# A recommender tower on one core: a tenth one-hot feature in two blocks, and overlapped halves at the end

## The chip, the cores and the metric

One core of one Trainium2 chip. The engines are PE (TensorE, matrix products and transposes), DVE (VectorE), ACT (ScalarE), POOL (GpSimd) and SP (SyncE, which here only issues DMAs). The metric is the device time of one execution in microseconds (us). Lower is better.

## The reference

2048 samples. Each has a dense vector of 128 numbers and 26 ids; each id picks a row of 128 numbers out of its own table (1000, 1250, 12500 or 125000 rows). The 27 vectors of a sample are multiplied with one another; the 351 products above the diagonal go, with the dense vector twice, through three layers.

```python
e = jnp.stack([tbl_0[ids[:, 0]], ..., tbl_25[ids[:, 25]]], axis=1)
combined = jnp.concatenate([dense_features[:, None, :], sparse_features], axis=1)
interactions = jnp.einsum('bfd,bgd->bfg', combined, combined)
iu, ju = jnp.triu_indices(F, k=1)            # F = 27
z = jnp.concatenate([dense_features, interactions[:, iu, ju]], axis=1)
h = jnp.concatenate([z, r_dense_features], axis=1)
h = jnp.maximum(h @ W_top1 + b_top1, 0.0)    # 607 -> 512
h = jnp.maximum(h @ W_top2 + b_top2, 0.0)    # 512 -> 256
y = h @ W_top3                               # 256 -> 1
```

## The kernel before

The batch runs in 8 blocks (n = 0 to 7) of 256 samples; a block has two halves, j = 0 and 1, of 128. There is no scheduler: each engine has its program written out, and semaphores tie them together. PE, ACT, DVE and SP have the blocks as a hardware loop, POOL has them unrolled.

**Features by gather.** 17 features (`ROW_FEATS`, five groups `ROW_BANKS` of 4, 4, 4, 4 and 1) are fetched by POOL, one indirect DMA for each feature and half (L378): 34 in a block, 272 in all. POOL fills `rows[:, j]` for the next block once PE has transposed the old rows (`x_done`). PE transposes a group into `bank_x` (`transpose_rows`, L399), ACT copies it to `XT` (L582), and DVE does so for groups 1 and 3 of half 1 (L725).

**Features by one-hot.** Nine features with 1000 rows (`ONEHOT_FEATS`) are looked up by products. Their tables lie in SBUF as 125 partitions by 8 rows, split into a high and a low part (ACT L567, DVE L691). For each of the 8 rows DVE compares the ids with the row's number (L707, 72 comparisons in a block, in a ring of 16 buffers), and PE multiplies with the high and the low table (L434, L435). 16 of the comparisons are made ahead, in the block before. ACT copies two features at a time to `XT` (L574).

**The pairs.** `interactions(n, j)` (L417) multiplies each sample's 27 vectors with each other, 256 small products for two groups of 64 samples; DVE copies the results from PSUM (L719, `g_evac`), SP writes them to DRAM (L293), and reads them back turned, pair by pair, in 12 DMAs (L250).

**The layers** run a block late: in the body of block n PE does `layer1`, `layer2` and `layer3` of block n-1, with split operands. Each sits in a `pe.If(n > 0)`. The order on PE in a block is: lookups of features 0 to 8 with the transposes of half 0 after every second one, layer 1, pairs of half 0, layer 2, transposes of half 1, layer 3, pairs of half 1.

**The end.** The last block has no block behind it. Each of its halves is written on its own (`write_last`, L302), read back (L250), and put through the layers with plain f32 products (`last_layers`, L506 to L526), half 0 and then half 1.

**The start.** In block 0 the tables arrive one by one through four staging buffers, and the casts of the weights (`ITEMS` after the tables) stand in ACT's and DVE's programs between the copies that block 0's pairs need.

## Time and profile before

| | |
|---|---|
| median of 3 runs | 383.08 us (382.5 to 383.36) |
| profiled execution, its time | 382.46 us |
| its span | 380.7 us |
| PE busy | 322.6 us (85%) |
| POOL busy | 263.9 us (69%), 283 instructions |
| DVE busy | 243.3 us (64%) |
| ACT busy | 107.4 us (28%) |
| mean granted clock of PE | 0.964 |

The span goes from the first to the last instruction; the other 1.8 us of the execution lie around it. A share of busy time is a mean over the start, the loop and the end, which have different limits. POOL's gathers show as some 0.95 us of work with 0.3 us of issue between two of them, so the engine is taken though 69% reads like slack.

### The profile page before, as it was taken

Reading aid. Unit: us, or ns where it says so; the run is one execution under the profiler, and the core shown is the slowest. Engines: PE = TensorE matmul, PEld = TensorE weight load, DVE = VectorE, ACT = ScalarE, POOL = GpSimd, SP = SyncE. Lnnn points to the kernel's source line nnn. Section 1 sums busy time; section 2 is a strip of 40 time slices with the busy share of each in tenths; the row PEclk is TensorE's granted clock in tenths of the full one; section 3 lists DMA queues with packets and bytes.
Section 4 is the critical chain, followed back from the end, with each engine's and each line's share of the span. In section 5 each row is a group of like instructions: output and inputs, shape, how many; then the busy total and the mean of one; then the engine's idle time right before and its main releaser. Section 6 shows DMA issues by size and latency. Waiting matters only on the chain.

```text
span 380.7 us, 14654 instructions
## 1 busy us (share of the span) xinstructions
PE 322.6 (85%) x6156; PEld 296.2 (78%) x6156; DVE 243.3 (64%) x670; ACT 107.4 (28%) x231; POOL 263.9 (69%) x283
## 2 busy tenths in 40 slices
PE   0756676999899989999899989997999789997177
PEld 0755456999799978998799969995999669985166
DVE  2989783984589377948496649845793739732000
ACT  2444420242223422242133122422225112422001
POOL 6777777777777777777777777777777777772020
PEclk9999966999999999999999999999999989999779
DMA  7999623452245324452436225622444234222120
GB/s 184 264 244 294 206 61 103 127 159 85 70 156 145 113 63 151 101 164 66 143 90 178 55 86 149 173 70 64 156 129 128 67 106 121 59 55 74 17 69 2
DMA packets 31535, 45.16 MB, mean 119 GB/s; under 512 B 19477, under 2 KB 21181, under 8 KB 31522
## 3 DMA queue, kind: packets, MB, share of 16 engines
q1 hardware_dynamic: 22150, 27.02, 23.8%
q0 software_dynamic: 8832, 17.90, 18.4%
q8 instruction: 7, 0.11, 0.1%
q10 hardware_dynamic: 540, 0.06, 0.1%
q14 instruction: 6, 0.05, 0.0%
HBM read 37.88 MB, written 7.09 MB: 118 GB/s over the span
## 4 chain that ended last, share of the span: by engine, by line
PE 56%; POOL 14%; issue 8%; DMA 7%; DVE 7%; SPq 3%; ACT 2%; ACTq 1%; DVEq 0%
POOL rows L378 14%; PE bank_oh L434 14%; PE bank_oh L435 13%; PE bank_c L417 10%; PE bank_x L399 6%; DVE onehot L707 5%; PE bank_m L442 3%; PE bank_m L443 3%; PE bank_m L446 3%; DMA stage<-tbl_dram 3%; SPq L250 2%; DVE tab_low L691 2%; PE bank_m L492 2%; DMA prods_last_dram<-stage 2%; DMA ids_b<-ids_onehot_dram 1%
## 5 line engine op out<-in xcount | busy, mean ns | idle before, releaser
L378 POOL DMA_INDIRECT rows<-tbl_dram,idx x272 | 260.7, 958 | 83.8 <-issue 79.5
L707 DVE TENSOR_SCALAR onehot<-ids_b,row_id 125x256 fp32r<-125x256 int32 x576 | 180.3, 389 | 10.2 <-DMA ids_b<-ids_onehot_dram 5.7
L434 PE MATMUL bank_oh<-onehot,tab_high 125*128 125x256 f32 x576 | 150.3, 298 | 22.7 <-DVE tab_low L691 11.4
L435 PE MATMUL bank_oh<-onehot,tab_low 125*128 125x256 f32 x576 | 143.0, 285 | 0.0
L434 PEld LDWEIGHTS bank_oh<-onehot,tab_high 125*128 125x128 f32 x576 | 111.6, 194 | 29.9 <-issue 15.2
L435 PEld LDWEIGHTS bank_oh<-onehot,tab_low 125*128 125x128 f32 x576 | 111.9, 194 | 0.0
L417 PE MATMUL bank_c<-XT 128*27 128x27 f32 x4096 | 54.7, 197 | 15.9 <-ACT XT L582 6.9
L417 PEld LDWEIGHTS bank_c<-XT 128*27 128x27 f32 x4096 | 46.6, 108 | 24.8 <-issue 21.9
L574 ACT COPY XT<-bank_oh 128x256 f32<-128x256 f32 (+1 forms) x80 | 31.6, 482 | 92.0 <-PE bank_oh L435 91.9
L399 PE MATMUL bank_x<-ident,rows 128*128 128x128 f32 x272 | 44.3, 283 | 6.6 <-DMA rows<-tbl_dram,idx 5.3
L719 DVE COPY stage<-bank_c 128x432 f32<-128x432 f32 x32 | 19.3, 605 | 39.7 <-PE bank_c L417 36.0
L582 ACT COPY XT<-bank_x 128x512 f32<-128x512 f32 (+1 forms) x64 | 39.8, 622 | 6.8 <-PE bank_x L399 6.8
L399 PEld LDWEIGHTS bank_x<-ident,rows 128*128 128x128 f32 x272 | 32.3, 144 | 11.4 <-issue 7.4
L744 DVE SCALAR_TENSOR_TENSOR h_low<-bank_m,h_high 128x512 fp32r<-128x512 f32 x14 | 9.7, 692 | 43.9 <-ACT h_high L602 43.9
L442 PE MATMUL bank_m<-zt_high,w_high 126*128 126x256 f32 (+1 forms) x84 | 23.8, 284 | 0.0
L443 PE MATMUL bank_m<-zt_high,w_low 126*128 126x256 f32 (+1 forms) x84 | 23.8, 283 | 0.0
L446 PE MATMUL bank_m<-zt_low,w_high 126*128 126x256 f32 (+1 forms) x84 | 23.7, 282 | 0.0
L608 ACT ACTIVATE stage<-bank_m,b_sb 128x256 f32<-128x256 f32 x14 | 5.9, 470 | 43.3 <-PE bank_m L446 43.3
L602 ACT ACTIVATE h_high<-bank_m 128x512 fp32r<-128x512 f32 x14 | 8.4, 597 | 29.4 <-PE bank_m L446 29.4
L442 PE MATMUL bank_m<-h_high,w_high 128*128 128x256 f32 x56 | 16.2, 290 | 0.0
L725 DVE COPY XT<-bank_x 128x512 f32<-128x512 f32 x16 | 10.9, 681 | 8.3 <-PE bank_x L399 8.3
L446 PEld LDWEIGHTS bank_m<-zt_low,w_high 126*128 126x128 f32 (+1 forms) x84 | 16.1, 191 | 0.0
(55 smaller groups left out, 243.5 us busy)
## 6 DMA issues: line engine op xcount, KB each, us to landing
prods_dram<-stage SPq DMA_DIRECT2D x7, 864.0 KB
rows<-tbl_dram,idx POOLq DMA_INDIRECT x272
ids_b<-ids_onehot_dram SPq DMA_DIRECT2D x8, 512.0 KB, 3.8
stage<-tbl_dram SPq DMA_DIRECT2D x9, 448.0 KB
ids_b<-ids_onehot_dram SPq DMA_DIRECT2D x8, 384.0 KB, 4.4
ids_b<-ids_onehot_dram SPq DMA_DIRECT2D x8, 256.0 KB, 3.7
stage<-prods_dram SPq DMA_DIRECT2D x56, 31.5 KB
xd_raw<-dense_t_dram SPq DMA_DIRECT2D x8, 128.0 KB, 2.3
```

The source lines that it names most:

```text
L378: nc.gpsimd.indirect_dma_start(out=rows[:, j, at, :], out_offset=None, in_=tables[ROW_FEATS[at] - 1], in_offset=bass.IndirectOffsetOnAxis( ...
L399: last = nc.tensor.transpose(bank_x[(XB * j + g) % 2][:, i * SUB:(i + 1) * SUB], rows[:, j, at, :], ident[:, :])
L417: last = nc.tensor.matmul(bank_c[h][32 * s:32 * s + FEATS, q * FEATS:(q + 1) * FEATS], x, x, start=True, stop=True, tile_position=(0, 32 * s))
L434: nc.tensor.matmul(out, tab_high[0:KROWS, at, :], moving, start=(k == 0), stop=False)
L435: last = nc.tensor.matmul(out, tab_low[0:KROWS, at, :], moving, start=False, stop=(k == KTS[t] - 1))
L442: nc.tensor.matmul(out, w_h, a_h, start=first, stop=False)
L443: nc.tensor.matmul(out, w_l, a_h, start=False, stop=False)
L446: return nc.tensor.matmul(out, w_h, a_l, start=False, stop=last)
L574: last = nc.scalar.copy(xt_feat[j][:, :, OH_BASE + t0:OH_BASE + t1], src[:, j * SUB:(j + 1) * SUB, :])
L582: nc.scalar.copy(xt_feat[j][:, :, 1 + ROW_AT[g]:1 + ROW_AT[g + 1]], src).then_inc(x_evac_act, 1)
L707: nc.vector.tensor_scalar(onehot[0:KROWS, at % OH_RING, :], ids_b[0:KROWS, t, :], row_id[KTS[t]][0:KROWS, k:k + 1], None, ALU.is_equal).th ...
L719: nc.vector.tensor_copy(dst, src).then_inc(g_evac, 1)
```

## The change

- **A tenth one-hot feature in blocks 2 and 3.** Feature 24 (1250 rows, group 4 of `ROW_BANKS`, alone in it) is no longer gathered in these blocks. POOL leaves out its four gathers. Its table is loaded (640 KB in two halves, `EXTRA_A` and `EXTRA_B`) and split; DVE makes 10 more comparisons (`make_extra`), PE does 20 more products (`lookup_extra`), and ACT copies it with the ninth feature.
- **PE's order.** Transposes of group 3, half 0, stand behind the ninth lookup in every block, and there and ahead of layer 3 an If with an Else picks the form with nine or ten.
- **The start.** The casts of the three weights stand behind block 0's copies; the first ids are loaded by ACT's queue, one feature alone.
- **The end.** SP writes half 0 before it stores y of the block before, and half 1 before any of its own reads; the reads go over SP, POOL and ACT; half 0's relus are DVE's; layer 1 goes by operand over four banks, and each 128 outputs have a semaphore of their own. W2 is loaded a second time, into `ids_b`, for these layers.

Three places, in the order of the programs. First ACT in block 0: `w1_high` and `w2_high` are the weights' casts, `bank_oh` and `bank_x` feed the copies to `XT`. Before:

```order
L567 CAST tab_high<-stage 125x1024 [waits stage_in0]
L567 CAST w1_high<-w1_raw 128x512 [waits dense_w_sum,w_in0]
L574 COPY XT<-bank_oh1 128x128x2 [waits onehot_used]
...
L582 COPY XT<-bank_x1 128x128x4 [waits x_done]
L567 CAST w1_high<-w1_raw 128x1536 [waits w_in1]
L574 COPY XT<-bank_oh0 128x128 [waits onehot_used]
...
L582 COPY XT<-bank_x0 128x128 [waits x_done]
L567 CAST w2_high<-w2_raw 128x1024 [waits w_in2]
L582 COPY XT<-bank_x1 128x128x4 [waits x_done]
```

The same place of the changed kernel:

```order
L631 CAST tab_high<-stage 125x640 [waits extra_in0]
L643 COPY XT<-bank_oh1 128x128x2 [waits onehot_used]
...
L661 CAST xd_high<-xd_raw 128x256
L643 COPY XT<-bank_oh0 128x128 [waits onehot_used]
...
L650 COPY XT<-bank_x1 128x128x4 [waits x_done]
L650 COPY XT<-bank_x0 128x128 [waits x_done]
L650 COPY XT<-bank_x1 128x128x4 [waits x_done]
L631 CAST w1_high<-w1_raw 128x512 [waits dense_w_sum,w_in0]
L631 CAST w1_high<-w1_raw 128x1536 [waits w_in1]
```

The copies of half 0 moved ahead of the weights' casts; the cast of the tenth table's first half stands ahead of them.

Second PE in its loop, from the end of the eighth lookup (into `bank_oh1`) to layer 1 (into `bank_m0`). Before:

```order
L393 REGISTER_ALU [waits rows_ready0_3]
L399 MATMUL bank_x1<-ident,rows 128x128 [waits x_evac_act]
L399 MATMUL bank_x1<-ident,rows 128x128 x3
L426 REGISTER_ALU
L432 REGISTER_ALU [waits split_low,oh_evac]
L434 MATMUL bank_oh0<-onehot,tab_high 128x256 [waits onehot_made]
...
L391 ISA
L393 REGISTER_ALU [waits rows_ready0_4]
L399 MATMUL bank_x0<-ident,rows 128x128 [waits x_evac_act]
L537 COMPARE_AND_BRANCH
L442 MATMUL bank_m0<-xd_high,w1_high 128x256 [waits xd_low_ready,xd_high_ready,split_low]
```

The changed kernel, from the end of the ninth lookup on:

```order
L592 COMPARE_AND_BRANCH
L437 REGISTER_ALU [waits rows_ready0_3]
L443 MATMUL bank_x1<-ident,rows 128x128 [waits x_evac_act]
...
L495 MATMUL bank_oh0<-onehot,tab_high 128x256 [waits extra_made]
...
L592 UNCONDITIONAL_BRANCH
...
L437 REGISTER_ALU [waits rows_ready0_4]
L443 MATMUL bank_x0<-ident,rows 128x128 [waits x_evac_act]
L595 UNCONDITIONAL_BRANCH
L598 COMPARE_AND_BRANCH
L502 MATMUL bank_m0<-xd_high,w1_high 128x256 [waits xd_low_ready,xd_high_ready,split_low]
```

The four transposes into `bank_x1` moved behind the ninth lookup, and two bodies stand where one did.

Third SP after its loop. Before:

```order
L250 DMA stage<-prods_dram 112x1x64 x4
L307 DMA y_dram<-stage 1x256 [waits y_copied]
L302 DMA prods_last_dram<-stage 128x864 [waits g_evac,z_low_ready]
L250 DMA stage<-prods_last_dram 126x1x32 [waits g_last_out0]
L250 DMA stage<-prods_last_dram 126x1x32 x7
L250 DMA stage<-prods_last_dram 112x1x32 x4
L302 DMA prods_last_dram<-stage 128x864 [waits g_evac]
L250 DMA stage<-prods_last_dram 126x1x32 [waits g_last_out1]
L250 DMA stage<-prods_last_dram 126x1x32 x3
```

The changed kernel:

```order
L307 DMA ids_b<-W2_dram 128x2x256 [waits onehot_made]
L307 DMA ids_b<-W2_dram 128x2x256
L325 DMA prods_last_dram<-stage 128x864 [waits g_evac]
L271 DMA stage<-prods_last_dram 126x1x32 [waits g_last_out0,z_low_ready]
L271 DMA stage<-prods_last_dram 126x1x32 x7
L329 DMA y_dram<-stage 1x256 [waits y_copied]
L325 DMA prods_last_dram<-stage 128x864 [waits g_evac]
L271 DMA stage<-prods_last_dram 126x1x32 [waits g_last_out1]
L271 DMA stage<-prods_last_dram 126x1x32 x3
L271 DMA stage<-prods_last_dram 112x1x32
```

The write of half 0 moved ahead of the store of y, and between it and the write of half 1 stand 8 reads where 12 stood.

The diff, cut to its core:

```diff
-ORDER = [0] + ROW_FEATS + ONEHOT_FEATS
+ORDER = [0] + ROW_FEATS + ONEHOT_FEATS[8:] + ONEHOT_FEATS[:8]
...
+FIRST_TEN, LAST_TEN = 2, 3
+EXTRA = ROW_FEATS[-1]
+EXTRA_K = 10
...
-OH_PARTS = [(0, 2), (2, 5), (5, N_OH)]
+OH_PARTS = [(0, 1), (1, 2), (2, 5), (5, N_OH + 1)]
...
+        w2_raw = ids_b[:, 0:4, :].bitcast(F32)
...
-        bank_last = [bank_m, bank_c]
+        bank_last = bank_m + bank_oh
...
+            sp.wait_ge(split_low, N_OH - 3)
+            load_item(W_DENSE)
+            sp.wait_ge(split_low, N_OH - 2)
+            load_item(EXTRA_A)
+            load_item(W_PAIRS)
+            sp.wait_ge(split_low, N_OH - 1)
+            load_item(W_2)
...
+            turn_products(BLOCKS - 2)
+            sp.wait_ge(onehot_made, BLOCKS * OH_ALL)
+            load_w2(w2_raw, w2_again)
+            write_last(0)
             sp.wait_ge(z_low_ready, BLOCKS)
-            write_last(0)
-            read_products(sp, flat_last[0], zt_last[0], range(3), z_last_in[0])
+            sp.wait_ge(g_last_out[0], 16)
+            for t in range(2):
+                read_products(sp, flat_last[0], zt_last[0], t, range(COLS), z_last_in[0])
...
+            store_y(BLOCKS - 2)
             write_last(1)
-            read_products(sp, flat_last[1], zt_last[1], (0,), z_last_in[1])
+            sp.wait_ge(g_last_out[1], 16)
+            read_products(sp, flat_last[1], zt_last[1], 0, range(COLS), z_last_in[1])
+            read_products(sp, flat_last[1], zt_last[1], 2, (0,), z_last_in[1])
...
-                for g in range(XB):
+                for g in range(XB - 1 if is_ten(n) else XB):
...
+            read_products(pool, flat_last[0], zt_last[0], 2, range(COLS), z_last_in[0])
             pool.wait_ge(g_last_out[1], 16)
-            read_products(pool, flat_last[1], zt_last[1], (2,), z_last_in[1])
+            read_products(pool, flat_last[1], zt_last[1], 1, range(COLS), z_last_in[1])
...
+                pe.wait_ge(split_low, ITEMS)
+                out = bank_oh[(OB - 1) % 2][:, 0:BLOCK]
+                for k in range(EXTRA_K):
+                    at = OH_ALL + k
+                    if k % OH_CHUNK == 0:
+                        pe.wait_ge(extra_made, n * EXTRA_K + min(k + OH_CHUNK, EXTRA_K))
+                    moving = onehot[0:KROWS, at % OH_RING, :]
+                    nc.tensor.matmul(out, tab_high[0:KROWS, at, :], moving, start=(k == 0), stop=False)
+                    last = nc.tensor.matmul(out, tab_low[0:KROWS, at, :], moving,
+                                            start=False, stop=(k == EXTRA_K - 1))
+                last.then_inc(extra_used, 1)
...
+                outs = [b[:, 0:SUB] for b in bank_last]
+                for m, out in enumerate(outs):
+                    nc.tensor.matmul(out, w1_raw[:, 0, m * P:(m + 1) * P], xd_last[j], start=True, stop=False)
+                for t, size in enumerate(Z_SIZE):
+                    pe.wait_ge(z_last_in[j][t], 16 * COLS)
+                    for m, out in enumerate(outs):
+                        last = nc.tensor.matmul(out, w1_raw[0:size, t + 1, m * P:(m + 1) * P],
+                                                zt_last[j][0:size, t, :], start=False, stop=(t == 2))
+                        if t == 2:
+                            last.then_inc(l1_last, 1)
...
-                    if t % 2 and t // 2 < XB:
+                    if t in (1, 3, 5):
                         transpose_rows(n, 0, t // 2)
-                for g in range(N_OH // 2, XB):
-                    transpose_rows(n, 0, g)
+                with pe.If((n >= FIRST_TEN) & (n <= LAST_TEN)):
+                    transpose_rows(n, 0, 3, groups=2)
+                    lookup_extra(n)
+                with pe.Else():
+                    transpose_rows(n, 0, 3)
+                    transpose_rows(n, 0, 4)
...
+                transpose_rows(n, 1, 2)
+                with pe.If((n >= FIRST_TEN) & (n <= LAST_TEN)):
+                    transpose_rows(n, 1, 3, groups=2)
                     layer3(n)
-                for g in range(4, XB):
-                    transpose_rows(n, 1, g)
+                with pe.Else():
+                    transpose_rows(n, 1, 3)
+                    with pe.If(n > 0):
+                        layer3(n)
+                    transpose_rows(n, 1, 4)
...
+            round_item(EXTRA_A)
+            lookups_to_xt(0, 3)
+            round_dense(0)
+            lookups_to_xt(0, 4)
+            rows_to_xt(0, 0, 3)
+            rows_to_xt(0, 0, 4)
             rows_to_xt(0, 1, 0)
-            round_dense(0)
+            for i in (W_DENSE, W_PAIRS, W_2):
+                round_item(i)
+            rows_to_xt(0, 1, 2)
+            rows_to_xt(0, 1, 4)
+            round_item(EXTRA_B)
...
+            read_products(act, flat_last[1], zt_last[1], 2, (1, 2, 3), z_last_in[1])
+            act.wait_ge(y_out, 16 * BLOCKS)
+            copy_last(0)
+            for m in (0, 2):
+                act.wait_ge(l1_last, HID1 // P + m + 1)
+                nc.scalar.activation(h1_last[1][:, m, :], bank_last[m][:, 0:SUB],
+                                     ACT.Relu).then_inc(h1_last_ready[m], 1)
+            act.wait_ge(l2_last, 3)
+            nc.scalar.activation(h2_last[1][:, 0, :], bank_x[0][:, 0:SUB], ACT.Relu,
+                                 bias=b2_sb[:, 0:1]).then_inc(h2_last_ready[0], 1)
+            copy_last(1)
...
+            def make_extra(n):
+                for k in range(EXTRA_K):
+                    at = OH_ALL + k
+                    if chunks_until(at - OH_RING + 1) > chunks_until(at - OH_RING):
+                        dve.wait_ge(onehot_used, n * OH_CHUNKS + chunks_until(at - OH_RING + 1))
+                    nc.vector.tensor_scalar(onehot[0:KROWS, at % OH_RING, :], ids_b[0:KROWS, N_OH, :],
+                                            row_id[EXTRA_K][0:KROWS, k:k + 1], None,
+                                            ALU.is_equal).then_inc(extra_made, 1)
...
+            def steps(n, ten, extras, more=True):
                 make_onehots(n, AHEAD, OH_ALL)
+                if ten:
+                    make_extra(n)
+                else:
+                    dve.sem_inc(extra_made, EXTRA_K)
...
+            remainder(EXTRA_A)
+            add_dense_w()
+            make_onehots(1, 0, AHEAD // 2)
+            dve.wait_ge(split_low, N_OH)
+            dve.wait_ge(dense_w_sum, 1)
+            g_from_psum(0, 0, 0)
+            remainder(W_DENSE)
+            remainder(W_PAIRS)
+            g_from_psum(0, 0, 1)
+            rows_to_xt(0, 1, 1)
+            remainder(W_2)
+            rows_to_xt(0, 1, 3)
+            dense_low(0)
+            remainder(EXTRA_B)
...
+            for m in range(HID1 // P):
+                relu_last_1(0, m)
+            for m in range(HID2 // P):
+                relu_last_2(0, m)
+            for m in (1, 3):
+                relu_last_1(1, m)
+            relu_last_2(1, 1)
```

## Rows read from the trace of the kernel before

**Rows 1.** The page: busy time of the engines, and the chain that ended last.
```profile
PE 322.6 (85%) x6156; PEld 296.2 (78%) x6156; DVE 243.3 (64%) x670; ACT 107.4 (28%) x231; POOL 263.9 (69%) x283
PE 56%; POOL 14%; issue 8%; DMA 7%; DVE 7%; SPq 3%; ACT 2%; ACTq 1%; DVEq 0%
```

**Rows 2.** The waits: who for whom: us in total, times, longest.
```profile
PE bank_x L399 <- DMA rows<-tbl_dram,idx: 5.3, 3, 2.4
```

**Rows 3.** Groups of instructions by line: count, busy us, mean ns, idle before.
```profile
L378 POOL DMA_INDIRECT rows<-tbl_dram,idx x272 | 260.7, 958 | 83.8 <-issue 79.5 <-PE bank_x L399 3.0 <-DMA idx<-idx_rows_dram 1.3
```

**Rows 4.** Timeline of PE (start, us, what): blocks' first products, the last pairs.
```profile
64.23 0.57 PE L434 MATMUL bank_oh<-onehot,tab_high 125*128 125x256 f32 x1 [0.45 <-issue]
...
105.30 0.38 PE L434 MATMUL bank_oh<-onehot,tab_high 125*128 125x256 f32 x1 [0.43 <-issue]
...
185.74 0.38 PE L434 MATMUL bank_oh<-onehot,tab_high 125*128 125x256 f32 x1 [0.43 <-issue]
...
226.20 0.38 PE L434 MATMUL bank_oh<-onehot,tab_high 125*128 125x256 f32 x1 [0.43 <-issue]
...
349.32 2.38 PE L417 MATMUL bank_c<-XT 128*27 128x27 f32 x256 [0.77 <-ACT XT L582]
```

**Rows 5.** Timeline of DVE, block 2: its one-hots, what follows them.
```profile
106.54 17.37 DVE L707 TENSOR_SCALAR onehot<-ids_b,row_id 125x256 fp32r<-125x256 int32 x56 [0.40 <-PE bank_oh L435]
```

**Rows 6.** Timeline of PE, block 3, features 7 and 8, transposes between; block 0's skip.
```profile
162.63 0.28 PE L435 MATMUL bank_oh<-onehot,tab_low 125*128 125x256 f32 x1
162.75 0.60 PE L399 MATMUL bank_x<-ident,rows 128*128 128x128 f32 x4
163.10 0.36 PE L434 MATMUL bank_oh<-onehot,tab_high 125*128 125x256 f32 x1
...
164.20 0.39 PE L434 MATMUL bank_oh<-onehot,tab_high 125*128 125x256 f32 x1
...
53.15 0.40 PE L417 MATMUL bank_c<-XT 128*27 128x27 f32 x13 [1.90 <-issue]
53.48 3.11 PE L399 MATMUL bank_x<-ident,rows 128*128 128x128 f32 x13
58.82 3.03 PE L417 MATMUL bank_c<-XT 128*27 128x27 f32 x195 [2.24 <-DVE XT L725]
```

**Rows 7.** Timeline of all engines: the fifth table, and around block 0's pairs.
```profile
24.05 1.22 DVE L691 TENSOR_TENSOR tab_low<-stage,tab_high 125x1024 fp32r<-125x1024 f32 x1 [1.70 <-ACT tab_high L567]
43.98 0.78 ACT L574 COPY XT<-bank_oh 128x256 f32<-128x256 f32 x2
47.75 1.38 PE L417 MATMUL bank_c<-XT 128*27 128x27 f32 x115 [1.77 <-ACT XT L582]
55.57 2.53 DVE L707 TENSOR_SCALAR onehot<-ids_b,row_id 125x256 fp32r<-125x256 int32 x8
```

**Rows 8.** Timeline of the end, all engines.
```profile
341.65 0.61 DVE L719 COPY stage<-bank_c 128x432 f32<-128x432 f32 x1 [1.38 <-PE bank_c L417]
349.16 0.35 SPq L302 DMA_DIRECT2D prods_last_dram<-stage  x1
351.76 0.61 DVE L719 COPY stage<-bank_c 128x432 f32<-128x432 f32 x1 [0.51 <-PE bank_c L417]
352.43 9.10 SPq L250 DMA_DIRECT2D stage<-prods_last_dram  x12
361.57 0.46 SPq L302 DMA_DIRECT2D prods_last_dram<-stage  x1
363.08 0.79 PE L510 MATMUL bank_m<-stage,w_raw 113*128 113x128 f32 x2 [2.05 <-DMA stage<-prods_last_dram]
374.76 0.83 PE L510 MATMUL bank_c<-stage,w_raw 126*128 126x128 f32 x6
```

**Rows 9.** Stretches: us, busy of PE, PEld, DVE, ACT, POOL, granted clock, DMA.
```profile
355.00:357.00 2.00, 0.00 (x0) 0.00 (x0) 0.00 (x0) 0.00 (x0) 0.00 (x0) 0.91 0.11 18
357.00:359.00 2.00, 0.79 (x2) 0.50 (x2) 0.00 (x0) 0.00 (x0) 0.00 (x0) 0.50 0.15 23
```

More of the change, by code:

```diff
@@ L631, in steps @@
                 relu_h2(n - 1)
-                rows_to_xt(n, 1, 2)
+                rows_to_xt(n, 1, 2, groups=2 if ten else 1)
                 copy_y(n - 1)
-                if XB > 4:
+                if not ten:
                     rows_to_xt(n, 1, 4)
-            for i in range(len(ITEMS)):
+            load_ids(act, 0, 0)
+            for i in range(N_OH):
                 round_item(i)
@@ L752, in steps @@
                 if more:
-                    make_onehots(n + 1, 0, AHEAD // 2)
-                g_from_psum(n, 0, not more)
+                    make_onehots(n + 1, 0, AHEAD // 2, behind_extra=extras)
+                for h in range(2):
+                    g_from_psum(n, 0, h, not more)
                 rows_to_xt(n, 1, 1)
@@ L757, in steps @@
                     dense_low(n)
-                    make_onehots(n + 1, AHEAD // 2, AHEAD)
+                    make_onehots(n + 1, AHEAD // 2, AHEAD, behind_extra=extras)
                 rows_to_xt(n, 1, 3)
-                g_from_psum(n, 1, not more)
+                for h in range(2):
+                    g_from_psum(n, 1, h, not more)
             for i in range(2):
@@ L775, in _ @@
             make_onehots(0, 0, K_AT[1], first=True)
-            for i, what in enumerate(ITEMS):
-                remainder(i)
-                if i < len(TABLE_ITEMS) and what[0] >= 1 and what[1] == 0:
-                    make_onehots(0, K_AT[what[0]], K_AT[what[0] + 1], first=True)
-            dve.wait_ge(split_low, len(ITEMS))
+            dve.sem_inc(extra_made, EXTRA_K)
+            for t in range(N_OH):
+                remainder(t)
+                if t:
+                    make_onehots(0, K_AT[t], K_AT[t + 1], first=True)
```

337 lines of the change are left out of this document (169 added, 168 removed).

## The prediction

> **What bounds the kernel now.** The page first: PE is busy 85% of the span, POOL 69%, and the chain that ended last runs 56% over PE and 14% over POOL's gathers [rows 1]. So two limits take turns. The group of gathers shows how: 272 of them at 0.96 us and nearly 0.30 us of issue behind each (79.5 us over 261 gaps), and only 3.0 us of waiting for PE in all [rows 3]. POOL runs at 1.25 us a gather from 2.8 us to 346 us and never rests: 34 gathers are 42.5 us a block. The timeline of PE gives the other limit: its blocks begin at 64.23, 105.30, 185.74 and 226.20 [rows 4], so blocks 2 and 3 take 40.22 us each, less than POOL's 42.5. PE began late and POOL catches it: the waits show PE held three times by a gather, 5.3 us in all [rows 2], and from 226.20 to the last pairs' end at 351.70 it takes 125.5 us [rows 4] where three free blocks would take 120.2 (2 x 40.22, and a last one without the 0.43 us of the loop's turn).
>
> Then the end. The last results leave PSUM at 352.37, and the span ends at 380.7: 28.3 us, in which nearly every row is a DMA's issue or its landing [rows 8]. Half 0's results were in SBUF at 342.26, but SP wrote them at 349.16, behind its store of y; then came 12 reads at 0.76 us, and only behind these the write of half 1, at 361.57, 9.2 us after its data was there.
>
> And the start: block 0's pairs begin at 47.75 behind ACT's copies, the second to last pair of which starts at 43.98, behind the weights' cast, though PE had its lookup ready near 40; the second pairs wait for a DVE copy that stood behind eight one-hots begun at 55.57, and begin at 58.82 [rows 6, 7].
>
> **The change, part by part.** Sums are made against the profiled execution: 380.7 us of span and 1.8 around it, 382.46 us, 0.6 below the median of the runs.
>
> *Gathers.* POOL loses 4 x 1.25 = 5.0 us. Its last gather, at 346.1 and landed 2.6 later for the one that PE needs, moves to 341, and no earlier limit than PE remains. What goes is PE's waiting: 125.5 - 120.2 = 5.3 us, and 0.2 in block 4 (40.46 to 40.22): **-5.5 us**, the whole of it only if PE is not held elsewhere. By the sums below PE reaches the last groups of each block 3 us or more behind their gathers.
>
> *Ten lookups.* In blocks 2 and 3 PE gains 20 products at 0.12 us (the spacing of starts in [rows 6]), 2.4 us, but DVE makes the one-hots, and it is the slower: 56 in 17.37 us, 0.31 us each [rows 5]; ten are 3.1 us. DVE sets the end of the lookups already: PE's last chunk of four waits for its one-hots at 164.20 [rows 6]. From that point PE used to need 1.1 us and a transpose; now the four transposes (0.35, and 0.09 of order), then chunks of 4, 4 and 2 that each follow DVE, and end 1.0 us behind its last: 4.1 against 1.25, less 0.1 for transposes left out. I take +2.75 a block, **+5.5 us** for both. The bounds are 2.0 (products alone, less the transposes) and 3.6 (DVE alone and the moved transposes). DVE's product for the low part of z then stands behind the ten one-hots; it ends 1.0 us behind them, and PE wants it 0.7 us into layer 1, so nothing is added.
>
> *Transposes of group 3.* They stood between features 7 and 8, where PE had time: it was waiting for DVE's one-hots anyway. Behind the ninth lookup they are on the path, 162.75 to 163.10 and the wait at 164.20 that becomes longer [rows 6]: 0.44 us in each of the five other blocks, **+2.2 us**. Between 0 and 0.44 each, and I take the upper end, since DVE is late in every block.
>
> *If with Else.* Two in a block, and in a nine-block each jumps over a body. The trace shows four Ifs in a block which cost nothing that can be seen, and in block 0, where they are skipped, thirteen transposes in 3.11 us with no hole at the skip of layer 2; it also shows the loop's turn, 0.43 us of idle [rows 4, 6]. Between 0 and 0.43 for one; I take 0.1, nearer to the skips: 14 of them are **+1.4 us**, at most 6.0. The Trainium skill ("Advanced Engine Details and Errata", Control Flow Timing) has about 51 ns for a branch and 108 ns for a compare-and-branch; by that the added ones cost some 2 us if nothing hid them, and an estimate by the page would be 0.6 us above mine. The trace hides the old ones wholly.
>
> *Start.* ACT's casts leave the way of the copies. The fifth table's landing sets DVE (it waits until 24.05 [rows 7]) and the DMA is full there, so the earlier first ids gain nothing, and 128 KB more of ids may cost 0.5 us. From there DVE's chain of tables and one-hots is as before and ends near 43.1; the copies of the ninth feature, of group 3 and of group 4 follow, and the first pairs begin near 46 and not at 47.75. Their 5.8 us stay. Then DVE copies group 1 at once, casts W2 (1.1 us), and copies group 3, with no one-hots between: the second pairs begin near 55.4 and not at 58.82. **-3.4 us**, between 0 (the tenth table's half lands late and holds ACT) and -5.
>
> *End.* Let W be the moment when the last results are out of PSUM. Half 0 is out 9.6 us before W. It is written at once and lands after 3.3 us (349.16 to 352.43 [rows 8]), its first 8 reads take SP 6.1 us, the store of y 0.3: SP is free about W+0.2 and writes half 1 there. That lands at W+3.5. Five reads on SP at 0.76, POOL's four and ACT's three run beside each other; the first four of SP are in at 3.5 + 3.0 + 1.55 (the last read's issue ended at 361.53, its product began at 363.08) = W+8.1. PE has done half 0 by then, since its input is there 1.5 us behind W and half 0 took 8 us at half clock for most of it. Twelve products of layer 1 are 2.7 us (0.83 for three [rows 8]), and from its end to the end of the span 5.1 us passed before (375.59 to 380.7); relus that start one by one save some 0.4. So the end takes 8.1 + 2.7 + 4.7 = 15.5 us in place of 28.3: **-12.8 us**. W2's second load sits where SP was idle for over 20 us. The bounds are 14 (the second operand's products hidden) and 19 (clock, below).
>
> Sum: -5.5 + 5.5 + 2.2 + 1.4 - 3.4 - 12.8 = -12.6. Span 368.1, execution 369.9 us; I say 370 us, since the median of runs lay 0.6 above the profiled one. The loop as a whole is a wash, and the end carries the result.
>
> **Rivals.**
>
> *The clock in the end.* Before, PE's granted clock went from full (2.4 GHz) to half (1.2 GHz) at about 357, after 4.5 us with two products in them [rows 9]. If the wait for half 1's reads brings it down, layer 1 and 2 of half 1 (4.7 us) double: 374 to 375 us. Against it: half 0's layers now fill this wait, and only about 1 us of idle is left.
>
> *The jumps cost what the loop's turn costs.* 14 x 0.43 = 6.0 in place of 1.4: 374.6 us. For it: the turn's 0.43 us in each block; against it: the skips in block 0.
>
> *PE is freer than I think.* The one-hots of the tenth feature cost 2.0 a block, the moved transposes and the Ifs nothing: -1.5 - 2.2 - 1.4, 364.9 us. POOL's floor is below: pairs' end at 346.7, so 364.7 us.
>
> *It doesn't do what it says:* half 1's write stays behind SP's eight reads, if half 0's results come late or the reads are slower than 0.76 us. SP is free at W+0.2 by my sum, so any delay goes straight into the end; 3 us more give 373 us. The rows of 12 reads in 9.10 us speak against it.
>
> *Slower.* PE's first pass over the loop shows holes that no semaphore explains: 1.90 us inside block 0's first pairs [rows 6], where PE waits for nothing but its own instructions. Later blocks don't show it. If the longer body no longer stays where the short one did, each of seven blocks pays such holes. It takes 13 / 7 = 1.9 us a block to eat the gain, and with two such holes a block the time is 370 + 7 x 3.8 = 396.6 us. Against it: the body grows by some 30 products over about 770, 4%. By the Trainium skill ("Advanced Engine Details and Errata", ISA Cache) TensorE's holds 128 KB, of which an estimate with two instructions a product and 64 bytes each takes 99 KB before and 103 KB after; so by the page it fits both times.
>
> **How the numbers follow.** The forecast 0.55 (its own range 367 to 373); the clock 0.12; the jumps 0.08; freer 0.12; SP late 0.09; slower 0.04. Less than 2 in 10 lie outside 365 to 375.5. A change of 0.2% (0.8 us) is about what can be told from none. Only the last rival ends above 382.3: slower 0.04, within 0.2% 0.01, faster 0.95.
>
> **What would show it.** In the changed profile: 268 gathers with POOL's last at 341; no wait of PE for a gather; blocks of 40.7 us (nine) and 43 us (ten); 20 products more in blocks 2 and 3 that wait for DVE; block 1 at about 60.8; the write of half 1 within 0.5 us of the last DVE copy, and the span's end 15 to 16 us behind it, at full clock. It is wrong if nine-blocks are over 41.5 us (jumps, holes), if half 1's write is over 1 us late, if PE's clock in the last 10 us is half, or if DVE's chain in the start ends past 45.

## The result and the profile after

The changed kernel takes 374.02 us (median of 4 runs, 372.77 to 374.73), beside 382.99 us for the kernel before on the same chip. The ratio is 0.976, with an interval of 0.973 to 0.979. The forecast was 370 us with a range of 365 to 375.5. So the sign and the range held, and the gain is 9 us where 13 were forecast. The profiled execution took 374.37 us with a span of 372.2 us, 8.5 less than before.

The page of the changed kernel, the two lines that answer to [rows 1]:

```profile
PE 329.3 (88%) x6192; PEld 301.2 (81%) x6192; DVE 252.9 (68%) x699; ACT 106.9 (29%) x226; POOL 264.9 (71%) x284
PE 73%; DVE 11%; DMA 7%; issue 6%; ACT 2%; SPq 1%; ACTq 0%; DVEq 0%
```

POOL had 14% of the chain that ended last, and now has no share of it. PE carries 73%. Four lines of the waits of PE (who for whom: us in all, times, longest):

```profile
PE bank_c L461 <- issue: 7.3, 5, 3.0
PE bank_c L461 <- ACT XT L650: 3.6, 5, 0.7
PE bank_c L461 <- DVE XT L819: 0.7, 1, 0.7
PE bank_x L443 <- DMA rows<-tbl_dram,idx: 0.4, 1, 0.4
```

The wait for gathered rows fell from 5.3 us [rows 2] to 0.4, and this 0.4 lies in block 0, at 16.7 us; from block 1 on PE waits for no gather. But another line grew: the pairs (`bank_c`) spend 7.3 us in "issue", where no semaphore holds them, and it was 2.9 before.

Timeline of PE in the changed kernel: block 0's pairs, the first products of blocks 1 to 5, and the last pairs. The answers to [rows 4].

```profile
46.89 1.40 PE L461 MATMUL bank_c<-XT 128*27 128x27 f32 x86 [0.18 <-issue]
51.33 2.06 PE L461 MATMUL bank_c<-XT 128*27 128x27 f32 x128 [3.05 <-issue]
55.61 0.76 PE L461 MATMUL bank_c<-XT 128*27 128x27 f32 x42 [2.22 <-issue]
...
60.20 2.08 PE L461 MATMUL bank_c<-XT 128*27 128x27 f32 x154 [0.67 <-DVE XT L819]
63.92 1.29 PE L461 MATMUL bank_c<-XT 128*27 128x27 f32 x102 [1.64 <-issue]
65.65 0.38 PE L479 MATMUL bank_oh<-onehot,tab_high 125*128 125x256 f32 x1 [0.43 <-issue]
...
106.90 0.38 PE L479 MATMUL bank_oh<-onehot,tab_high 125*128 125x256 f32 x1 [0.42 <-issue]
...
149.71 0.38 PE L479 MATMUL bank_oh<-onehot,tab_high 125*128 125x256 f32 x1 [0.43 <-issue]
...
192.33 0.38 PE L479 MATMUL bank_oh<-onehot,tab_high 125*128 125x256 f32 x1 [0.43 <-issue]
...
233.65 0.38 PE L479 MATMUL bank_oh<-onehot,tab_high 125*128 125x256 f32 x1 [0.43 <-issue]
...
352.41 3.29 PE L461 MATMUL bank_c<-XT 128*27 128x27 f32 x256 [0.74 <-ACT XT L650]
```

Cut at these starts, the difference of the two spans falls into six parts. "Forecast" is what the terms of the prediction put into each part.

| part | before, us | after, us | difference | forecast |
|---|---|---|---|---|
| up to block 1 | 64.23 | 65.65 | +1.4 | -3.4 |
| block 1 | 41.07 | 41.25 | +0.2 | +0.6 |
| blocks 2 and 3 (ten features) | 80.44 | 85.43 | +5.0 | +5.9 |
| block 4 | 40.46 | 41.32 | +0.9 | +0.4 |
| block 5 to the end of the last pairs | 125.50 | 122.05 | -3.4 | -3.4 |
| from there to the span's end | 29.0 | 16.5 | -12.5 | -12.8 |
| sum | 380.7 | 372.2 | -8.5 | -12.6 |

One row is wrong by 4.8 us, more than the whole miss of 4.1. The others come to 0.7 us less than their forecast, and some of their errors cancel.

The end on SP's queue (start, us to issue, count), for [rows 8]:

```profile
346.85 0.34 SPq L325 DMA_DIRECT2D prods_last_dram<-stage  x1
349.37 6.29 SPq L271 DMA_DIRECT2D stage<-prods_last_dram  x8
355.70 0.43 SPq L329 DMA_DIRECT2D y_dram<-stage  x1
356.39 0.35 SPq L325 DMA_DIRECT2D prods_last_dram<-stage  x1
358.83 4.48 SPq L271 DMA_DIRECT2D stage<-prods_last_dram  x5
370.68 0.27 SPq L391 DMA_DIRECT2D y_dram<-stage  x1
```

In the last stretch with layers the clock is full (columns as in [rows 9]):

```profile
364.00:368.00 4.00, 3.27 (x29) 3.22 (x29) 0.53 (x2) 0.56 (x2) 0.00 (x0) 1.00 0.02 4
```

DVE's last copy runs from 355.75 to 356.36, and half 1 is written at 356.39. Before it was written 9.2 us after its data was there.

### The profile page after: what moved, and what is told of

Read it like the earlier page. It is cut to its first block, busy times and chain, and to the rows that moved or that the text cites. A ratio compares the mean times of both kernels' runs of the same rounds, so it can differ in the third digit from the quotient of the medians.

```text
span 372.2 us, 14853 instructions
## 1 busy us (share of the span) xinstructions
PE 329.3 (88%) x6192; PEld 301.2 (81%) x6192; DVE 252.9 (68%) x699; ACT 106.9 (29%) x226; POOL 264.9 (71%) x284
## 4 chain that ended last, share of the span: by engine, by line
PE 73%; DVE 11%; DMA 7%; issue 6%; ACT 2%; SPq 1%; ACTq 0%; DVEq 0%
PE bank_oh L479 17%; PE bank_oh L480 15%; PE bank_c L461 14%; DVE onehot L793 8%; PE bank_x L443 7%; DMA stage<-tbl_dram 5%; PE bank_m L503 5%; PE bank_m L502 5%; PE bank_m L506 5%; DVE tab_low L770 2%; PE bank_m L552 2%; DMA stage<-prods_last_dram 1%; PE bank_oh L495 1%; DMA prods_last_dram<-stage 1%; ACT XT L650 1%
## 5 line engine op out<-in xcount | busy, mean ns | idle before, releaser
L479 PE MATMUL bank_oh<-onehot,tab_high 125*128 125x256 f32 x576 | 151.9, 301 | 21.6 <-DVE tab_low L770 9.9
L480 PE MATMUL bank_oh<-onehot,tab_low 125*128 125x256 f32 x576 | 144.8, 287 | 0.0
L479 PEld LDWEIGHTS bank_oh<-onehot,tab_high 125*128 125x128 f32 x576 | 112.9, 196 | 30.1 <-DVE onehot L793 16.3
L480 PEld LDWEIGHTS bank_oh<-onehot,tab_low 125*128 125x128 f32 x576 | 113.3, 197 | 0.0
L461 PE MATMUL bank_c<-XT 128*27 128x27 f32 x4096 | 57.0, 195 | 16.6 <-issue 7.3
L443 PE MATMUL bank_x<-ident,rows 128*128 128x128 f32 x268 | 42.0, 285 | 1.1 <-ACT XT L650 0.7
L650 ACT COPY XT<-bank_x 128x512 f32<-128x512 f32 (+1 forms) x60 | 37.0, 628 | 12.2 <-PE bank_x L443 12.1
L631 ACT CAST tab_high<-stage 125x1024 fp32r<-125x1024 f32 (+1 forms) x11 | 10.9, 992 | 21.6 <-DMA stage<-tbl_dram 21.6
L770 DVE TENSOR_TENSOR tab_low<-stage,tab_high 125x1024 fp32r<-125x1024 f32 (+1 forms) x11 | 13.0, 1180 | 4.8 <-ACT tab_high L631 4.8
```

Source lines behind the costliest of these rows:

```text
L443: last = nc.tensor.transpose(bank_x[(XB * j + g) % 2][:, i * SUB:(i + 1) * SUB], rows[:, j, at, :], ident[:, :])
L461: last = nc.tensor.matmul(bank_c[h][32 * s:32 * s + FEATS, q * FEATS:(q + 1) * FEATS], x, x, start=True, stop=True, tile_position=(0, 32 * s))
L479: nc.tensor.matmul(out, tab_high[0:KROWS, at, :], moving, start=(k == 0), stop=False)
L480: last = nc.tensor.matmul(out, tab_low[0:KROWS, at, :], moving, start=False, stop=(k == KTS[t] - 1))
L650: nc.scalar.copy(xt_feat[j][:, :, 1 + ROW_AT[g]:1 + ROW_AT[g + 1]], src).then_inc(x_evac_act, groups)
L770: nc.vector.tensor_tensor(low, src, high.bitcast(F32), ALU.subtract).then_inc(split_low, 1)
```

## The experiments

Theory at the outset: the end alone gives the gain; the rest of the change costs more than the waits for gathers that it removes. Two things of the trace had to be explained: the holes in block 0's pairs, and pairs of later blocks that take longer in the changed kernel, though their code is the same.

**The end alone.** The kernel before, with nothing changed but the end:

```diff
-            steps(BLOCKS - 2, False)
+            turn_products(BLOCKS - 2)
...
+            store_y(BLOCKS - 2)
             write_last(1)
-            read_products(sp, flat_last[1], zt_last[1], (0,), z_last_in[1])
+            sp.wait_ge(g_last_out[1], 16)
+            read_products(sp, flat_last[1], zt_last[1], 0, range(COLS), z_last_in[1])
...
-        bank_last = [bank_m, bank_c]
+        bank_last = bank_m + bank_oh
```

> The kernel before with the new end alone (order of writes, spread reads, layers by operand); start, loop and all 272 gathers as before. Theory (the end carries the gain, and start plus loop of the change cost some 4 us): the last results leave PSUM near 352.4 as before, the end takes 15.8 us as in the changed kernel, span 368.2, execution 370.0 us, faster than the whole change. Rival (the relief of POOL and the new start pay for themselves): 374 us or more, since the loop still waits for gathers and the end is then no shorter than what the whole change shows.

Measured: 370.02 us (369.4 to 371.63), ratio 0.966 (0.962 to 0.970), span 367.6. It is as expected, and the best of all kernels here that do the whole work: 4 us better than the changed kernel. Its loop still waits 3.0 us for gathers. So the start, the order on PE and the tenth feature together cost 4 us more than they save.

**The order of the write and the store of y.** The kernel with the end alone, with one line moved:

```diff
             turn_products(BLOCKS - 2)
+            store_y(BLOCKS - 2)
             write_last(0)
...
-            store_y(BLOCKS - 2)
             write_last(1)
```

> The end alone on the kernel before, but with the store of y put back ahead of the write of half 0. Theory (the order of SP's writes carries half of the end's gain): half 0 is written near 349, its eight reads end near 358.6 and half 1 is written at 358.7 in place of 352.5, so the end is 6 us longer: 376 us. Rival (the spread of the reads and the layers by operand carry it): within 1.5 us of the end alone, 370 to 371.5.

Measured: 377.84 us (376.7 to 378.36), ratio 0.987 (0.983 to 0.990). SP's queue in the kernel with the end alone:

```profile
343.00 0.33 SPq L301 DMA_DIRECT2D prods_last_dram<-stage  x1
345.86 6.25 SPq L248 DMA_DIRECT2D stage<-prods_last_dram  x8
352.16 0.43 SPq L305 DMA_DIRECT2D y_dram<-stage  x1
352.81 0.35 SPq L301 DMA_DIRECT2D prods_last_dram<-stage  x1
355.25 3.88 SPq L248 DMA_DIRECT2D stage<-prods_last_dram  x5
```

and with the store first:

```profile
348.95 0.26 SPq L305 DMA_DIRECT2D y_dram<-stage  x1
349.26 0.35 SPq L301 DMA_DIRECT2D prods_last_dram<-stage  x1
352.59 6.27 SPq L248 DMA_DIRECT2D stage<-prods_last_dram  x8
358.91 0.47 SPq L301 DMA_DIRECT2D prods_last_dram<-stage  x1
361.47 3.84 SPq L248 DMA_DIRECT2D stage<-prods_last_dram  x5
```

Moving one small store costs 7.8 us. It waits for layer 3 of the block before, the first write behind it becomes 6.3 us later, and the eight reads then stand in the way of the second write, 6.1 us later as well. Of the 12.5 us of the new end this order carries more than half. 6.1 us of it are the second write. The rest comes with the clock: PE waits 3.5 us for half 0's reads, the granted clock falls to half (0.50 from 360 to 364 us, where the end alone has 1.00), half 0's layers run at it, and half 1's begin at 367.51 in place of 359.28, 8.2 us later, which is the whole difference of the spans (375.8 and 367.6).

**Nine features everywhere.** The changed kernel without ten-blocks and Ifs (272 gathers; the tenth table is still loaded):

```diff
-FIRST_TEN, LAST_TEN = 2, 3
+FIRST_TEN, LAST_TEN = 8, 7
...
-                with pe.If((n >= FIRST_TEN) & (n <= LAST_TEN)):
-                    transpose_rows(n, 0, 3, groups=2)
-                    lookup_extra(n)
-                with pe.Else():
-                    transpose_rows(n, 0, 3)
-                    transpose_rows(n, 0, 4)
+                transpose_rows(n, 0, 3)
+                transpose_rows(n, 0, 4)
```

> The whole change without the ten lookups: nine one-hot features in every block, 272 gathers, no If with Else on PE, the tenth table still loaded and split though nothing reads it. Theory (PE bounds the loop after the change, POOL's relief is not needed): start as in the changed kernel (block 1 near 65.6), blocks of 41.3, last results at 353.7, 371.5 us, about 2.6 below the whole change. Rival (the gathers' limit comes back as soon as they are 272): waits for gathers of over 2 us and 374 us or more.

Measured: 373.48 us (372.06 to 373.57), ratio 0.974 (0.971 to 0.976). From block 2 on the blocks come every 41.3 to 41.45 us, as the nine-blocks of the changed kernel do (41.3 to 41.5). So the two Ifs and the jumps over their bodies cost nothing that can be seen, and the 1.2 us by which a nine-block grew must be in what is left, of which the moved transposes are the likeliest; a run below has them alone. Dropping the ten-blocks was to give 2.6 us, and gave 2.0 between the profiled spans and 0.5 between the medians, which the spread of the runs hardly tells from none. Blocks 2 and 3 are 2.7 us shorter together, but the last block is 1.6 us longer up to the end of its pairs: with four gathers more, PE waits 0.7 us for one there, and the first pairs run beside gathers again (3.8 us in place of 2.9).

**Group 3 back.** The changed kernel with group 3's transposes again between features 7 and 8:

```diff
-                    if t in (1, 3, 5):
+                    if t in (1, 3, 5, 7):
                         transpose_rows(n, 0, t // 2)
```

> The whole change with the four transposes of group 3, half 0, put back between features 7 and 8 in every block (the ten-blocks keep the tenth lookup). Theory A (their place costs 0.6 us a nine-block and no more): blocks of 40.8, time 374.0 - 3 = 371 us. Theory B (their place also moved PE's pairs to another phase against POOL's gathers, and the pairs' extra holes, 0.6 us a block, come from that): blocks of 40.2 to 40.3, time 374.0 - 5.5 = 368.5 us. Rival (the If with Else costs the time): blocks stay at 41.3 and the time at 374.

Measured: 372.69 us (371.79 to 373.08), ratio 0.971 (0.968 to 0.974). Blocks 4 to 6 take 40.3, 40.9 and 40.8 us, ten-blocks 42.7. So the move costs 0.6 to 1.0 us in each of these, 2.2 us together. In the median only 1.3 us came back, and the two intervals touch: block 1, the ten-blocks and the last block gained nothing. Gathers hold PE no more than in the changed kernel from block 1 on; the 1.9 us of waits for them on its page lie at 18 and 24 us, in block 0.

**The move alone.** The same from the other side: the kernel with the end alone, with group 3 behind the ninth lookup. ACT's copies stand in the same new order, which the lines below don't show.

```diff
-                    if t % 2 and t // 2 < XB:
+                    if t in (1, 3, 5):
                         transpose_rows(n, 0, t // 2)
-                for g in range(N_OH // 2, XB):
+                for g in range(3, XB):
                     transpose_rows(n, 0, g)
```

> The end alone on the kernel before, and group 3's transposes of half 0 moved behind the ninth lookup, nine features and 272 gathers, no If with Else. Theory (this move alone makes a block of PE 1.2 us longer, 41.4 in place of 40.2, and PE becomes the limit instead of the gathers): blocks 2 to 6 of 41.4, last results at 353.5, 371.5 us. Rival (the longer blocks come from the If with Else, the tenth table or the new start): blocks of 40.2 to 40.8 and 370 us.

Measured: 373.35 us (371.26 to 374.29), ratio 0.976 (0.973 to 0.979): 3.3 us worse than without the move in the medians, 1.8 us in the spans of the profiled executions. The blocks from block 2 on take 41.4 to 41.5 us, and the only wait for gathers is 0.4 us in the last block. With nine features and 272 gathers, moving four transposes makes PE alone the limit. It is the dearest piece of the change that a run shows. Layer 1 began 19.78 us into block 3 before and begins 20.36 into block 5 after: 0.58 us, near the 0.44 of the forecast (0.56 us in block 5 of this kernel against the end alone). The rest is in the two stages of pairs, which the forecast hadn't touched: some 0.4 us in each of block 5's. The pairs of half 0 in block 5, in the kernel with the end alone:

```profile
253.03 3.72 PE L423 MATMUL bank_c<-XT 128*27 128x27 f32 x256
```

and with the move:

```profile
256.71 4.15 PE L423 MATMUL bank_c<-XT 128*27 128x27 f32 x256
```

**No gathers in blocks 4 to 7.** Why can 256 equal products take 3.7 us or 4.15? Single starts in the changed kernel show pauses of some 0.27 us, at the same distance from the start of a gather on POOL. Gathers of block 4, POOL's timeline:

```profile
219.63 0.94 POOL L415 DMA_INDIRECT rows<-tbl_dram,idx  x1 [0.30 <-issue]
220.87 0.94 POOL L415 DMA_INDIRECT rows<-tbl_dram,idx  x1 [0.30 <-issue]
```

The pairs in eight slices of 0.08 us beside them (us, busy PE, busy PEld, granted clock, DMA share, GB/s; the count is of products that touch the slice):

```profile
219.45:219.53 0.08, 0.08 (x33) 0.08 (x21) 1.00 0.00 0
219.71:219.79 0.08, 0.05 (x5) 0.03 (x2) 1.00 0.00 0
219.90:219.98 0.08, 0.08 (x21) 0.08 (x20) 1.00 0.00 0
220.18:220.26 0.08, 0.00 (x0) 0.00 (x0) 1.00 1.12 256
220.55:220.63 0.08, 0.08 (x26) 0.08 (x17) 1.00 0.01 0
220.96:221.04 0.08, 0.01 (x2) 0.01 (x1) 1.00 0.00 0
221.15:221.23 0.08, 0.08 (x16) 0.08 (x17) 1.00 0.00 0
221.42:221.50 0.08, 0.03 (x4) 0.00 (x0) 1.00 0.22 51
```

PE is full in every second slice and has 0 to 5 products in the others. These lie 0.1 and 0.6 us behind a gather's start, and again 1.25 us later. The test: the changed kernel with POOL's gathers left out from block 4 on; these blocks use block 3's rows.

```diff
+                    if n > 3:
+                        continue
                     for at in range(ROW_AT[g], ROW_AT[g + 1]):
                         nc.gpsimd.indirect_dma_start(
```

> The whole change with POOL's gathers left out in blocks 4 to 7, whose rows stay those of block 3 (that part of the result is left out); everything else as in the changed kernel. Theory (each gather of POOL holds up PE's instruction stream twice, for 0.27 us, every 1.25 us; the pairs, at 9 ns a product, are the only work too fast to hide it): the 256 pair products of these blocks take 2.2 to 2.5 us in place of 3.75 to 3.95, without holes, and a nine-block takes 38.5 us in place of 41.4. Rival (the holes come from PE's own instructions or from DVE): pairs stay at 3.5 us or more and blocks at 40.5 to 41.4.

Measured: 355.4 us in one run, span 353.2. The pairs of half 1 in block 4 are:

```profile
221.70 2.38 PE L463 MATMUL bank_c<-XT 128*27 128x27 f32 x256 [0.74 <-ACT XT L652]
```

2.38 us where 3.94 stood, with the same code, and so in the later stages but the last. These blocks take 36.9 to 37.0 us, not 38.5 as expected. The two stages of pairs give 3.3 us of the 4.5. The other 1.2 lie ahead of layer 1, which begins 19.14 us into block 5 in place of 20.36: DVE makes its one-hots faster too. The 56 of block 6 in the changed kernel, and in this one:

```profile
276.36 17.49 DVE L793 TENSOR_SCALAR onehot<-ids_b,row_id 125x256 fp32r<-125x256 int32 x56 [0.70 <-PE bank_oh L480]
262.78 15.01 DVE L795 TENSOR_SCALAR onehot<-ids_b,row_id 125x256 fp32r<-125x256 int32 x56 [1.06 <-PE bank_oh L482]
```

That the gathers cause the pauses is shown. What of a gather it is (POOL's instruction, or the move of the rows, which coincides with one of the two pauses) stays open. Nor are gathers the only cause: the last pairs, behind the last gather, take 3.29 us in the changed kernel, 3.28 here and 3.12 with the end alone, but 2.38 in the kernel before [rows 4] and with the store of y first. In the first three the reads of half 0, eight on SP's queue and four on POOL's, run beside them, in the other two they don't. So the new end costs 0.7 to 0.9 us in the last pairs, and that isn't in the forecast.

**Without the tenth table.** Nine features everywhere, and the loads, casts and remainders of the tenth table left out too:

```diff
-            load_item(EXTRA_A)
...
-            load_item(EXTRA_B)
...
-            round_item(EXTRA_A)
-            remainder(EXTRA_A)
```

> As the kernel with nine everywhere, but the tenth table (640 KB) and its ids are not loaded or split at all. Theory (PE's own instructions, fetched in pieces of 16 KB while it goes through the loop for the first time, come late in block 0's pairs because these loads fill the DMA queues): the holes of 3.05, 2.22 and 1.64 us in block 0's pairs shrink to what they were before (1.9 and 0.85), block 1 begins 2 to 4 us earlier, near 62, and the time is some 2 to 3 us below nine everywhere with the table. Rival (the holes come from where the pieces' borders lie in the code): holes and time as with the table, within 1 us.

Measured: 372.26 us (371.6 to 372.98), ratio 0.971 (0.968 to 0.974). The first hole in block 0's pairs fell from 2.7 to 1.2 us, but the others grew, and block 1 begins at 64.24 (64.95 with the table) where 62 was expected. So the table's 640 KB delay the first piece of code, and the holes don't go with them.

**Code shifted by 64 instructions.** In the kernel with the end alone, 64 instructions ahead of PE's loop, where PE waits for the first table in any case:

```diff
+            for _ in range(64):
+                pe.sem_inc(shift, 1)
             with pe.Fori(0, BLOCKS) as n:
                 steps(n)
```

> The kernel with the end alone, with 64 semaphore instructions of PE put ahead of its loop, where PE waits for the first table; nothing else differs. The question is what the holes of 1 to 3 us in block 0's pairs are. Theory (they are the fetches of PE's instructions in pieces of 256, two a product): the holes move by 64 instructions, 32 products earlier, from products 115 and 243 of the first pairs to 83 and 211, and from 195 of the second pairs to 163; the sum of the holes stays within 1 us, block 1 begins at 64 to 65.5, and the time is 370 to 371 us. Rival (they belong to what the other engines and the DMA do at that moment): the holes stay near their time, so the numbers of products ahead of them move only by how much earlier or later the pairs begin. Second rival (something at fixed products, such as a bank): holes at 115, 243 and 195 as before.

Measured: 370.41 us (369.71 to 371.45), ratio 0.966 (0.961 to 0.971), the same as without the shift. Block 0's pairs in the kernel with the end alone:

```profile
48.53 3.57 PE L423 MATMUL bank_c<-XT 128*27 128x27 f32 x243 [1.77 <-ACT XT L584]
53.44 0.30 PE L423 MATMUL bank_c<-XT 128*27 128x27 f32 x13 [1.34 <-issue]
...
58.61 2.99 PE L423 MATMUL bank_c<-XT 128*27 128x27 f32 x195 [2.70 <-DVE XT L729]
62.79 0.92 PE L423 MATMUL bank_c<-XT 128*27 128x27 f32 x61 [1.19 <-issue]
```

and with the shift:

```profile
48.22 2.90 PE L424 MATMUL bank_c<-XT 128*27 128x27 f32 x211 [1.77 <-ACT XT L587]
52.26 0.77 PE L424 MATMUL bank_c<-XT 128*27 128x27 f32 x45 [1.14 <-issue]
...
58.31 2.74 PE L424 MATMUL bank_c<-XT 128*27 128x27 f32 x163 [2.08 <-DVE XT L732]
62.02 1.63 PE L424 MATMUL bank_c<-XT 128*27 128x27 f32 x93 [0.97 <-issue]
```

243 became 211 and 195 became 163: exactly 32 products, 64 instructions. The holes belong to places in the code, 256 instructions apart. The page counts 7 packets and 0.11 MB, 16 KB each, on q8, one of two queues of kind "instruction". The Trainium skill ("Runtime: NRT & Kernel Launch", Instruction fetch mechanics) has the same blocks of 16 KB and 256 instructions, and calls the crossing mostly hidden. The borders agree; hidden they are not, where 256 products take 2.38 us without gathers and 256 instructions, two a product, so last 1.2 us. In the changed kernel the first border comes 86 products behind the start, and a hole of 3.05 us follows.

The DMA records of the traces hold the times of these packets. Each hole in block 0's pairs ends 1.25 to 1.6 us behind the landing of one. For the first border in the first pairs the packet starts at 46.46 us in the kernel before, 1.3 us ahead of the first product, and at 48.86 in the changed one, 2.0 us behind it. From that start to the passing of the second border it is 6.7 and 6.8 us in these two, and 5.9 to 7.1 in all twelve kernels here. So the arrival of the code ends the stage, whenever the pairs begin. The kernel with the end and the move alone shows the same with the old start and without the tenth table:

```profile
47.26 1.69 PE L423 MATMUL bank_c<-XT 128*27 128x27 f32 x115
49.78 1.79 PE L423 MATMUL bank_c<-XT 128*27 128x27 f32 x128 [0.83 <-issue]
53.87 0.40 PE L423 MATMUL bank_c<-XT 128*27 128x27 f32 x13 [2.30 <-issue]
```

Its pairs have lost the wait of 1.77 us ahead of them and begin 1.3 us before those of the end alone, yet end 0.5 us behind them.

**Code shifted by 230 instructions.** The same edit with 230.

> The same with 230 instructions ahead of the loop. By the theory of pieces of 256 the borders in the first pairs fall at products 0 and 128, so the first of them lies in the wait ahead of the pairs; in the second pairs they fall at 80 and 208. If a fetch that lies in a wait is hidden, the first pairs lose one hole (about 1.3 us) and block 1 begins 0.5 to 1.5 us earlier than in the kernel with the end alone (64.2): 62.7 to 63.7, and the time is 368.5 to 369.5 us where POOL's gathers leave room, else 370. Rival (the fetches take their time one behind the other, wherever the borders are, since PE runs through the pairs faster than its code comes): block 1 begins within 0.5 us of 64.2 and the time is 370 us.

Measured: 385.73 us (median; nine of ten runs 385.07 to 387.48, one 459.71), ratio 1.007 (1.004 to 1.009). The first product of PE is at 37.44 us instead of 11.81 with 64 instructions: the 230 semaphore instructions start 0.15 us apart, and this was not hidden. The time therefore answers nothing. The places do: block 0's pairs break behind products 128 and 256 of the first stage and 208 of the second, as reckoned; at the reckoned 80 there is no hole. The border that lies in the wait saved nothing here: the two holes of the first stage are 2.19 and 1.96 us, where the end alone had one of 1.34, and the packet behind the first of them starts 1.5 us behind the first product.

**One ten-block.** The kernel with group 3 back, and the tenth feature in block 3 alone (270 gathers):

```diff
-FIRST_TEN, LAST_TEN = 2, 3
+FIRST_TEN, LAST_TEN = 3, 3
```

> The whole change with group 3's transposes put back between features 7 and 8, and ten lookups in block 3 alone (270 gathers). Theory (a ten-block costs PE 2.0 to 2.4 us and buys POOL 2.5; after the change PE is the limit, so one is enough): 2.2 us below the same kernel with two ten-blocks, 372.7 - 2.2 = 370.5 us. Rival (POOL's limit returns with 270 gathers): waits for gathers of 2 us or more in the last blocks, and 372.5 us.

Measured: 372.61 us (371.3 to 373.23), ratio 0.974 (0.970 to 0.977), beside 372.69 with two. Expected was a gain of 2 us. One ten-block less saves 1.9 us of PE's time (block 2 takes 40.75 us in place of 42.66), but in the profiled execution block 1 begins at 66.78 against 65.04, and the last block waits 0.75 us for a gather. Of the later start 0.8 us lie ahead of the pairs and some 0.8 in their larger holes; why was not settled.

## Why the prediction was right, and where it was wrong

**Right: the end** (-12.8 forecast, -12.5 measured). Every link held: half 0 written as soon as it was out, half 1 0.03 us behind the last copy, full clock to the end, 12 products in 2.7 us (from 364.78), then 4.7 us to the end. A write landed in 2.4 us, not 3.3; half 1's reads on SP took 0.9 us each, not 0.76; the two errors nearly cancel. What the reads of half 0 cost the last pairs, 0.9 us, was left out, and stands in the row above.

**Right: gathers** (-5.5). 268 gathers, the last at 343.95, where the forecast had 341: they took 967 ns each, not 958, which is 2.4 us in all. From block 1 on all 5.3 us of waits are gone.

**Right in sum, not in its parts: ten lookups** (+5.5, and 0.4 for Ifs, against +5.0). Layer 1 begins 22.87 us into block 2 against 19.78 before, +3.1 where 2.75 and an If's 0.1 stood. The ten one-hots on DVE took 3.30 us, near the 3.1 of the forecast, but they didn't set it: PE reaches them late, behind the moved transposes, at 127.15, and from there to layer 1 at 129.77 its 20 products follow each other at 0.12 us with one wait of some 0.05. The 3.1 us are the move, as in a nine-block (0.6), and PE's own products (2.5). The pairs took 0.4 and 0.7 us more. And something was gained that the forecast had left out: the fifth group's copy by ACT, for which PE waits 0.74 us before half 1's pairs in each nine-block, does not exist in a ten-block. The waits of the pairs for ACT's copy fell from 8 to 5: blocks 2, 3 and 0 have none.

**Mis-sized: the transposes and the Ifs.** Forecast +0.44 and +0.2 a nine-block, measured +1.1 and +1.2 together (41.32 and 41.46 against 40.22). The Ifs are 0. The moved transposes are 0.6 on their own, and 0.6 more because the pairs start at another moment between two gathers and meet more of their pauses (5 or 6 pauses in 256 products, before 4 or 5). In the table this shows little, because the last block runs out of gathers: its first stage of pairs took 2.9 us.

**Wrong: the start** (-3.4 forecast, +1.4 measured). The failed step is "Their 5.8 us stay". The first pairs began at 46.89, as forecast (46), and the stretch between the two stages and the second stage came as forecast too (3.8 and 5.45 us). But the first stage took 9.5 us. Its 5.8 us before were not all work: 1.9 us of them were a hole [rows 6] of the kind that the shifted code showed to be PE's own instructions, and the stage stood behind a wait of 1.77 us [rows 7], in which code could come in. With the earlier start only 0.18 us of that wait is left, and the holes are 5.3 us (3.05 and 2.22). The packets say what happened: PE can't pass the second border before some 6.7 us from the start of the first border's packet, and this packet started 2.4 us later than before, not earlier. In the five kernels without the tenth table, their code not shifted, it starts 1.1 to 1.3 us behind the last transposes ahead of the pairs; in the changed kernel these are 0.7 us later than before, and the packet comes 2.8 us behind them. The other 1.7 us go with the table's transfers: without the table the distance is 1.2 us, and 1.5 us of the first hole are gone. That the wait counts, and not the new start as a whole, the kernel with the end and the move alone shows: the wait is gone, and its holes are 3.1 us in place of 1.3. The prediction had seen the hole of 1.90 us and named its cause, yet used it only for a rival about later blocks, and kept the stage's length when it moved its start.

**The rivals.** The clock stayed full (it fell only with the store of y first, as the rival said it would when PE waits for reads), the jumps cost nothing, SP was in time. PE wasn't freer. The rival on instruction holes had the right mechanism in the wrong place: there is no such hole in later blocks, and all of it is in the first pass.

## What to carry to other kernels

When a stage is moved earlier, ask whether its length includes the arrival of something that keeps its own time: code of a first pass is such a thing, and the sum must then be made on arrivals and not on lengths. An operation that sits where an engine waits anyway is free only there; four transposes moved to the path cost 2 to 3 us here, about what all the waits for gathers that were left to win came to (3.0 us). And a change of several parts should be split before it is kept: the new end alone is worth 13 us, the kernel with it alone (370.0 us) beats both, and the rest took 4 back.

## What the hardware showed that was not expected

- A gather on POOL, one every 1.25 us, stops PE's stream of small products twice, for 0.2 to 0.3 us each. In blocks 1 to 6, 256 products took 3.5 to 4.15 us with gathers and 2.4 without. Gathers slow DVE too: 56 one-hots took 17.3 to 17.6 us beside them and 15.0 without. Blocks without gathers were 4.5 us shorter, 3.3 in the pairs and 1.2 in the lookups, which wait for DVE.
- On its first pass PE stopped at two or three of the places in block 0's pairs that lie 256 instructions apart, mostly for 1 to 3 us. The places move with the code, by exactly the number of instructions put ahead. A packet of 16 KB lands 1.25 to 1.6 us before each stop ends, and from one border to the next it takes 3.8 to 4.4 us where 128 products in a row need 1.2.
- An If with a taken or skipped body cost PE nothing that shows in blocks of 41.4 us. 230 semaphore increments in a row started 0.15 us apart.
